# An LSTM over windows on Trainium2: hidden states stored by position modulo four, and eight three-position slots in place of six

**Profiler page.** One profiled execution on the slowest core, in us unless ns is written; L12 is line 12 of the kernel. 1 busy time (PEld: TensorE's weight loads), 2 busy tenths in 40 slices (PEclk: granted clock), 3 DMA queues, 4 the chain that ended last, 5 costly groups with the idle time before them and its releaser, 6 DMA issues.

```text
span 420.9 us, 5792 instructions
## 1 busy us (share of the span) xinstructions
PE 408.1 (97%) x2082; PEld 329.0 (78%) x2082; DVE 327.3 (78%) x720; ACT 292.3 (69%) x532; POOL 47.2 (11%) x61
## 2 busy tenths in 40 slices
PE   8999999999999999999999999999999999899982
PEld 8999899987777888999998888888777665344782
DVE  4677767678768877877777788879799797597895
ACT  1465566668766867667776655566789988794776
POOL 1830000000000000000000000000470000580400
PEclk9999999999999999999999999999999999999997
DMA  8330210000810000000000000000000000000036
GB/s 295 144 101 1 63 39 2 2 0 0 338 62 2 1 0 2 0 0 2 1 2 0 1 2 0 0 2 0 0 2 2 1 0 2 1 0 0 2 150 249
DMA packets 5931, 15.45 MB, mean 37 GB/s; under 512 B 784, under 2 KB 1296, under 8 KB 5520
## 3 DMA queue, kind: packets, MB, share of 16 engines
q1 hardware_dynamic: 5616, 14.83, 9.6%
q10 hardware_dynamic: 288, 0.26, 0.2%
HBM read 10.90 MB, written 4.19 MB: 36 GB/s over the span
## 4 chain that ended last, share of the span: by engine, by line
PE 61%; DVE 24%; ACT 11%; issue 2%; DMA 1%; DVEq 0%; ACTq 0%
PE bank L437 12%; PE bank L441 12%; PE bank L438 12%; PE bank L447 7%; PE bank L655 7%; PE bank L597 5%; DVE lnst L1289 3%; PE bank L571 3%; DVE cell L1062 2%; DVE hbuf L1075 2%; ACT gg L766 2%; DVE x_res L1096 2%; DVE ynat L986 2%; DVE gi L1060 2%; ACT gi L709 1%
## 5 line engine op out<-in xcount | busy, mean ns | idle before, releaser
L766 ACT ACTIVATE gg<-cell 128x512 f32<-128x512 f32 (+1 forms) x50 | 30.6, 613 | 58.8 <-DVE cell L1062 42.6
L437 PE MATMUL bank<-h_hi,lw_lo 128*128 128x512 f32 (+1 forms) x182 | 70.7, 388 | 0.0
L441 PE MATMUL bank<-h_lo,lw_hi 128*128 128x512 f32 (+1 forms) x182 | 70.6, 388 | 0.0
L438 PE MATMUL bank<-h_hi,lw_hi 128*128 128x512 f32 (+1 forms) x182 | 70.5, 388 | 0.0
L437 PE MATMUL bank<-hs_hi,lw_lo 128*128 128x512 f32 (+1 forms) x128 | 49.6, 388 | 0.2 <-DVE hs_hi L1088 0.2
L709 ACT ACTIVATE gi<-bank,lbias 128x512 f32<-128x512 f32 (+1 forms) x66 | 44.1, 668 | 8.2 <-PE bank L441 6.2
L441 PE MATMUL bank<-hs_lo,lw_hi 128*128 128x512 f32 (+1 forms) x128 | 49.1, 384 | 0.0
L438 PE MATMUL bank<-hs_hi,lw_hi 128*128 128x512 f32 (+1 forms) x128 | 48.9, 382 | 0.0
L709 ACT ACTIVATE go<-bank,lbias 128x512 f32<-128x512 f32 (+1 forms) x66 | 44.6, 676 | 0.0
L709 ACT ACTIVATE gg<-bank,lbias 128x512 f32<-128x512 f32 (+1 forms) x66 | 44.3, 671 | 0.0
L406 POOL TENSOR_SCALAR x<-x,lnsm 128x128 f32<-128x128 f32 x16 | 13.3, 843 | 275.1 <-DVE lnsm L1124 275.1
(11 more groups left out here) (135 smaller groups left out, 795.6 us busy)
## 6 DMA issues: line engine op xcount, KB each, us to landing
x_res<-xs_dram SPq DMA_DIRECT2D x2, 2048.0 KB, 11.0
out_dram<-x SPq DMA_DIRECT2D x16, 256.0 KB, 2.0
xt_in<-xT_dram SPq DMA_DIRECT2D x15, 256.0 KB, 3.5
lw_raw<-lw_dram SPq DMA_DIRECT2D x1, 1536.0 KB, 8.3
mats<-mats_dram SPq DMA_DIRECT2D x1, 384.0 KB, 5.2
lw_raw<-lw_dram SPq DMA_DIRECT2D x1, 256.0 KB, 5.0
xt_in<-xT_dram ACTq DMA_DIRECT2D x1, 192.0 KB, 3.7
mats<-mats_dram SPq DMA_DIRECT2D x1, 192.0 KB, 3.5
```

Source lines behind the costliest of these rows:

```text
L437: nc.tensor.matmul(out, lw_lo[:, wk, cols], hi, start=start, stop=False)
L438: nc.tensor.matmul(out, lw_hi[:, wk, cols], hi, start=False, stop=False)
L441: return nc.tensor.matmul(out, lw_hi[:, wk, cols], lo, start=False, stop=stop)
L766: nc.scalar.activation(gg[:, s, 0:n], cell[:, s, 0:n], ACT.Tanh).then_inc(w.tanh_ready, 1)
```

**Starting point.**

- time, median of 3 runs: 422.24 us (422.09 to 423.08)
- profiled execution: its time, its span: 423.09 us, 420.9 us
- granted TensorE clock, mean: 0.994 of full speed
- busy: PE, PEld, DVE, ACT, POOL: 408.1, 329.0, 327.3, 292.3, 47.2 us
- matmul instructions: 2082
- chain that ended last: PE 61%, DVE 24%, ACT 11%
- chain's lines L437, L438, L441 (split products): 12% each

**Task.**

```python
h = relu(einsum('ts,bsh->bth', adj, x @ Wg0 + bg0))       # B=64, T=128, H=128
h = relu(einsum('ts,bsh->bth', adj, h @ Wg1 + bg1))
for p in range(1, 5):                                     # windows of p positions
    nw = T // p
    wins = h[:, :nw * p, :].reshape(B * nw, p, H)
    last = lstm_last(Wih[p-1], Whh[p-1], bih[p-1], bhh[p-1], wins)   # i, f, g, o gates
    h = h.at[:, arange(nw) * p + (p - 1), :].set(last.reshape(B, nw, H))
x = layernorm(x + h)
# then: (adj + I) normalised, two linear layers with batch norm, residual, layernorm
```

**Patch.** Position t of h is stored at row `t % 4 * 32 + t // 4`. To this end the last graph product takes a copy of the adjacency with its columns in that order (`adj_rows`, one more transfer of 64 KB). A slot of two positions then reads 16 rows in succession, and so does a slot of four. The windows of three positions of a half are dealt out by the window's remainder by four, in slots of 11, 11, 10 and 10 windows (352 and 320 columns), whose rows lie three apart; there are eight such slots in place of six of 448 columns, and 28 steps per stream in place of 25. The residual `x_res` stays in the order of positions.

```diff
-WIN = {2: 16, 3: 14, 4: 16}
-SLOTS = (
-    ((2, 0, 0), (2, 0, 2), (2, 1, 0), (2, 1, 2), (3, 0, 0), (3, 0, 2), (3, 1, 1), (4, 0, 0), (4, 1, 0)),
-    ((2, 0, 1), (2, 0, 3), (2, 1, 1), (2, 1, 3), (3, 0, 1), (3, 1, 0), (3, 1, 2), (4, 0, 1), (4, 1, 1)),
-)
+ROWS = T // 4
+SLOTS = tuple(tuple([(2, half, s + 2 * c) for half in range(2) for c in range(2)]
+                    + [(3, half, s + 2 * c) for half in range(2) for c in range(2)]
+                    + [(4, half, s) for half in range(2)]) for s in range(2))
+def count(p, i):
+    return len(range(i, T // 3, 4)) if p == 3 else 16
+def first_row(p, i, j):
+    if p == 2:
+        return (2 * (i % 2) + j) * ROWS + i // 2 * 16
+    if p == 4:
+        return j * ROWS + i * 16
+    t = 3 * i + j
+    return t % 4 * ROWS + t // 4
...
 def sources(p, half, i):
-    first, last = i * WIN[p] * p, (i + 1) * WIN[p] * p - 1
-    size = WIN[p - 1] * (p - 1)
-    n = (T // (p - 1)) // WIN[p - 1]
-    return [slot_done(p - 1, half, k) for k in range(first // size, min(last // size, n - 1) + 1)]
+    if p == 3:
+        ends = sorted({(3 * i + j) % 4 // 2 for j in range(3) if (3 * i + j) % 2})
+        return [slot_done(2, half, e + 2 * c) for e in ends for c in range(2)]
+    return [slot_done(3, half, k) for k in range(4)]
...
         def windows(buf, p, half, i, j):
-            n = WIN[p] * p
-            return buf[:, half, i * n:(i + 1) * n, :].rearrange("p (w j) b -> p w j b", j=p)[:, :, j, :]
+            row, step = first_row(p, i, j), 3 if p == 3 else 1
+            return buf[:, half, row:row + step * (count(p, i) - 1) + 1:step, :]
-        def wb(ap, p):
-            return ap[:, 0:WIN[p] * HB].rearrange("p (w b) -> p w b", b=HB)
+        def wb(ap, n):
+            return ap[:, 0:n * HB].rearrange("p (w b) -> p w b", b=HB)
...
-            sp.dma_start(mats[:, NFIRST * P:], mats_d[:, NFIRST * P:]).then_inc(mats_in, 16)
+            sp.dma_start(mats[:, NFIRST * P:], mats_d[:, NFIRST * P:-P]).then_inc(mats_in, 16)
+            sp.dma_start(adj_rows[:, :], mats_d[:, -P:]).then_inc(rows_in, 16)
...
+                pe.wait_ge(rows_in, 16)
                 for q in range(Q):
                     pe.wait_ge(hw_ready, r * Q + q + 1)
-                    data_stationary(q, ynat, adjT, ag2_done)
+                    data_stationary(q, ynat, adj_rows[:, :], ag2_done)
...
-                    last = split_products(wb(bank[4 * s + c], p), ihw(p), gate, hi, lo, True, j == 0)
+                    last = split_products(wb(bank[4 * s + c], count(p, i)), ihw(p), gate, hi, lo, True, j == 0)
...
             def add_early(half, i):
                 dve.wait_ge(xres_in[half], 16)
-                for of, n in (slot_done(3, half, c) for c in range(3)):
+                for of, n in (slot_done(3, half, c) for c in range(4)):
                     dve.wait_ge(win[of].h_full, n)
-                V.tensor_tensor(early(x_res, half, i), early(x_res, half, i), early(hT, half, i),
-                                ALU.add).then_inc(early_sum, 1)
+                x_at, h_at = early(half, i)
+                V.tensor_tensor(x_at, x_at, h_at, ALU.add).then_inc(early_sum, 1)
```

More of the change, by code:

```diff
@@ L165, in build @@
         go = at("go", 168, [P, 2, NT])
+        adj_rows = at("adj_rows", 160, [P, P])
         cell = at("cell", 172, [P, 2, NT])
@@ L206, in build @@
         first_in, graph_in, mats_in, vecs_in = sem("first_in"), sem("graph_in"), sem("mats_in"), sem("vecs_in")
-        x_first = sem("x_first")
+        x_first, rows_in = sem("x_first"), sem("rows_in")
         lw_in = [sem("lw_in0"), sem("lw_in1")]
@@ L277, in windows, with last_positions, early @@
         def windows(buf, p, half, i, j):
-            n = WIN[p] * p
-            return buf[:, half, i * n:(i + 1) * n, :].rearrange("p (w j) b -> p w j b", j=p)[:, :, j, :]
-        def wb(ap, p):
-            return ap[:, 0:WIN[p] * HB].rearrange("p (w b) -> p w b", b=HB)
-        def early(buf, half, i):
-            return buf[:, half, i * 32:(i + 1) * 32, :].rearrange("p (w j) b -> p w j b", j=4)[:, :, 0:3, :]
+            row, step = first_row(p, i, j), 3 if p == 3 else 1
+            return buf[:, half, row:row + step * (count(p, i) - 1) + 1:step, :]
+        def wb(ap, n):
+            return ap[:, 0:n * HB].rearrange("p (w b) -> p w b", b=HB)
+        def last_positions(buf, half, i):
+            return buf[:, half, i * 64:(i + 1) * 64, :].rearrange("p (w j) b -> p w j b", j=4)[:, :, 3, :]
+        def early(half, i):
+            return (x_res[:, half, i * 32:(i + 1) * 32, :].rearrange("p (w j) b -> p j w b", j=4)[:, 0:3, :, :],
+                    hT[:, half, :, :].rearrange("p (j w) b -> p j w b", j=4)[:, 0:3, i * 8:(i + 1) * 8, :])
         def one_buf(n):
@@ L547, in window_step @@
                     for c, gate in enumerate(ALL_GATES):
-                        split_products(wb(bank[4 * s + c], p), hhw(p), gate, wb(hs_hi[:, s, :], p),
-                                       wb(hs_lo[:, s, :], p), False, True,
+                        split_products(wb(bank[4 * s + c], count(p, i)), hhw(p), gate,
+                                       wb(hs_hi[:, s, :], count(p, i)), wb(hs_lo[:, s, :], count(p, i)), False, True,
                                        None if c else (w.h_ready, k)).then_inc(w.gate_done, 1)
@@ L751, in window_gates @@
                 w = win[s]
-                p, _, _, j = STEPS[s][k]
-                n = WIN[p] * HB
+                p, _, i, j = STEPS[s][k]
+                n = count(p, i) * HB
                 if k == 0:
@@ L763, in window_tanh @@
                 w = win[s]
-                n = WIN[STEPS[s][k][0]] * HB
+                p, _, i, _ = STEPS[s][k]
+                n = count(p, i) * HB
                 act.wait_ge(w.cell_ready, k + 1)
@@ L1049, in step_cell @@
                 w = win[s]
-                p, _, _, j = STEPS[s][k]
-                n, before = WIN[p] * HB, gates_before(s, k)
+                p, _, i, j = STEPS[s][k]
+                n, before = count(p, i) * HB, gates_before(s, k)
                 c, i, f, g = (x[:, s, 0:n] for x in (cell, gi, gf, gg))
@@ L1067, in h_places @@
                     return tuple(windows(x, p, half, i, j) for x in (hT, h_hi, h_lo))
-                return tuple(wb(x[:, s, :], p) for x in (hbuf, hs_hi, hs_lo))
+                return tuple(wb(x[:, s, :], count(p, i)) for x in (hbuf, hs_hi, hs_lo))
             def step_full(s, k):
                 w = win[s]
-                p, _, _, _ = STEPS[s][k]
+                p, _, i, _ = STEPS[s][k]
                 dve.wait_ge(w.gate_read, gates_before(s, k + 1))
                 dve.wait_ge(w.tanh_ready, k + 1)
-                V.tensor_tensor(h_places(s, k)[0], wb(go[:, s, :], p), wb(gg[:, s, :], p),
+                V.tensor_tensor(h_places(s, k)[0], wb(go[:, s, :], count(p, i)), wb(gg[:, s, :], count(p, i)),
                                 ALU.mult).then_inc(w.h_full, 1)
@@ L1084, in step_parts @@
                     dve.wait_ge(xres_in[half], 16)
-                    x_at = windows(x_res, p, half, i, j)
+                    x_at = last_positions(x_res, half, i)
                     V.tensor_tensor(x_at, x_at, full, ALU.add).then_inc(w.h_ready, 1)
@@ L1373 @@
             [a(L0_gnn_Wg0), row(L0_gnn_bg0), adj.T, adj, a(L0_gnn_Wg1), row(L0_gnn_bg1),
-             a(L1_gnn_W1).T, w2], axis=1)),
+             a(L1_gnn_W1).T, w2, adj.T[:, np.arange(T).reshape(ROWS, 4).T.reshape(T)]], axis=1)),
         "lw": np.ascontiguousarray(np.concatenate([wT(L0_gnn_Wih), wT(L0_gnn_Whh)[:, 1:]], axis=1)),
```

**After the run.** The kernel needs nearly the same time, 0.26% more.

The changed kernel takes 423.44 us (423.05 to 424.57, 20 runs), the kernel before 422.32 us (421.80 to 423.53, 20 runs, taken beside it): a ratio of 1.0026, 95% interval 1.0019 to 1.0033.

The account below looks back on a forecast made before the run. It took TensorE's matmul starts to set the pace from about 94 to 310 us. Dense columns -2.7, shorter slots +2.6 and waits +0.3 us summed to about nothing: 422.4 us, range 420.4 to 425.8.

Parts of the forecast that it names:

- A total of nothing, 422.4 us and no move beyond 0.3%: Whole kernel: gains and costs about cancel, giving 422.4 us; chance 0.42 of staying within 0.3%.
- the two terms of TensorE's work: Window stage, distances between matmul starts: -2.7 us from dense columns and +2.6 us from shorter three-position slots.
- Dense columns save 2.4 to 3.1 us: Strided 512-column matmuls on h: 348 become dense, each 0.007 to 0.009 us shorter, 2.4 to 3.1 us less.
- Shorter slots cost 2.6 us by their starts: Three-position slots: 342 matmuls at 0.203 us become 456 at 0.158 us on average, 2.6 us more.
- Weight loads do not hold the short products up: Products of 352 and 320 columns: weight loading should not hold up starts 0.158 us apart.
- the rival in which they start 0.19 us apart (436 us): Shorter slots: weight loads don't overlap, 456 matmuls start 0.19 us apart, 14 us more, about 436 us; chance one in ten.
- Only some 0.3 us of waits open: Chain between steps: 0.3 us of clearance stays before the hs_hi matmul; a few waits add some 0.3 us in all.
- the claim that TensorE sets the pace of the whole stage: From about 94 to 310 us, TensorE's matmuls start one behind the other; VectorE and ScalarE stay below it.
- The milder way to the slower side: a wait of 0.4 us per short step, some 3 us: Steps of the shorter slots: a wait of 0.4 us each, some 3 us slower; no chance of its own given.
- The extra transfer at the start was to hide: Kernel start: the extra 64 KB transfer should hide, with no term in the sum.

**Why the total was right, and its terms were not.**

The main cause of the outcome: in the window stage, from the first to the last window product, the change did shorten TensorE's own work (the sum of the usual distances between its starts) by 3.3 us, but TensorE's work did not set the end at the transitions between steps. There ScalarE and VectorE read the gates and make the next state (cell, tanh, h and its two parts) while TensorE is busy with the other stream, and with less of that work to cover them TensorE waited 4.2 us more (2.9 us before, 7.1 us after). When one operation of VectorE was cut to a quarter of its columns, which touches nothing of TensorE, the waiting fell to 1.4 us and the changed kernel from 423.4 to 417.3 us; the kernel before, with the same cut, fell only from 422.3 to 420.6 us.

Point by point, as the prediction put it:

- **A total of nothing, 422.4 us and no move beyond 0.3%.** Measured 423.44 us, 0.26% slower. That the total held was luck: the two terms of TensorE's work came out 3.2 us better than forecast, and the waits 3.9 us worse.
- **Dense columns save 2.4 to 3.1 us.** Mechanism right, size too low. With dense columns alone TensorE's work in the stage shrinks by 3.8 us; the strided 512-column matmuls went from 0.238 us on average to 0.227. The prediction had read 0.237 and 0.228 from one stretch of rows.
- **Shorter slots cost 2.6 us by their starts.** Mis-sized: with the eight shorter slots alone they cost 0.5 us. The prediction drew a line through 512 and 448 columns and put 352 and 320 columns at 0.164 and 0.151 us; they take 0.160 and 0.1467. Its own 0.025 us for 64 columns would have given 0.166 and 0.153 and a cost of 3.2 us, so a slip in the sum brought it nearer. An error of 0.004 us per matmul is 2 us over 456 matmuls, and the starts it read are printed to 0.01 us.
- **Weight loads do not hold the short products up.** Right. Loads last 0.188 us each in the profile, and the 320-column products start 0.1467 us apart; the rival in which they start 0.19 us apart (436 us) is dead.
- **Only some 0.3 us of waits open.** This is the step that failed: 4.2 us opened. The prediction opened with the claim that TensorE sets the pace of the whole stage, since its matmuls start one behind the other. But a matmul lasts 0.4 us in the profile and the next starts after 0.23, so rows without a gap, and a busy share near 100%, hide waits up to the difference. It then measured the clearance at one transition, in the three-position slots, and at the state's first part only. The 21 matmuls that cover it shrank by 0.9 us, as forecast, but 0.12 us of the 0.69 was left instead of 0.3, so the chain had become shorter by some 0.3 us, not by 0.6. And the second part, hs_lo, comes one operation later, had 0.44 us of clearance, and was late. At two-position and four-position steps it did not look, and there TensorE already ran into waits before the change.
- **The milder way to the slower side: a wait of 0.4 us per short step, some 3 us.** It came, but smaller: waiting at the products of the shorter slots grew by 1.4 us. The other 2.8 us opened at the 512-column products of the two-position and four-position steps, where the prediction looked for none.

That TensorE met waits at those steps before the change stands in the old trace. A transition between two-position steps in the kernel before (all engines; the bracket is idle time and what ended it):

```profile
128.65 0.43 DVE L1088 CAST hs_hi<-hbuf 128x512 fp32r<-128x512 f32 x1
...
129.13 0.50 PE L437 MATMUL bank<-hs_hi,lw_lo 128*128 128x512 f32 x1 [0.23 <-DVE hs_hi L1088]
```

and in the changed kernel:

```profile
127.59 0.43 DVE L1115 CAST hs_hi<-hbuf 128x512 fp32r<-128x512 f32 x1
...
128.07 0.50 PE L462 MATMUL bank<-hs_hi,lw_lo 128*128 128x512 f32 x1 [0.44 <-DVE hs_hi L1115]
```

In both kernels TensorE starts 0.05 us after the part is written. The 21 matmuls before it became some 0.01 us shorter each, and the idle time grew by 0.21 us. At the four-position steps the state is ready in time in both kernels but for one transition of the changed one; there TensorE waits for ScalarE to read the gates and free their banks, once before (0.20 us of idle time) and three times after (0.22, 0.34 and 0.35 us). With dense columns alone 2.5 of the 3.8 us saved came back as waiting; with shorter slots alone 1.6 us of waiting came in, as a shorter slot covers less time with 21 matmuls while VectorE's operations shrink by less than their columns (an addition or product takes 0.62 us at 448 and 0.52 at 352).

The extra transfer at the start was to hide, and nothing of it shows: with it the first window product comes at 92.8 and 93.0 us, without it at 92.9 to 94.8 us in four kernels, one profile each.

**What to carry to other kernels.**

Where two streams take turns so that one covers the other's dependent operations, a gain on the covering engine counts only as far as the covered chain is shorter: look at every kind of transition for how long before its use the awaited operand is ready, and take the last operand (here the low part), not the first. A busy share of a pipelined engine cannot show this; distances between starts, and the idle time ahead of weight loads with its releaser, can. And make the covered chain shorter first: the same layout loses 1.1 us with the long chain and gains 3.3 us with the short one (made short here by leaving work out).

**What the runs showed of the hardware.**

- Stride of the moving operand. A 512-column float32r operand of sixteen runs of 32 elements, 256 or 512 bytes from run to run, made matmuls start 0.238 us apart on average (0.233 to 0.244) against 0.227 for dense columns. Runs of the same length three rows (384 bytes) apart cost nothing that shows: in the changed kernel's three-position slots, strided and compact products of 320 columns both start 0.147 us apart. Why is open.
- Column count. From 512 to 320 dense or three-row columns the distance fell from 0.227 to 0.1467 us, 0.00042 us per column, with 0.013 us left over if the line is drawn on to zero columns, at a granted clock of 1.00 from 92 to 311 us, the full 2.4 GHz level. At 352 columns 0.160 us lies on this line; at 448 columns 0.203 us lies 0.003 above it, strided and compact alike, which no run explains. The Trainium skill, "TensorE: Matmul & The Clock Gate", section "Back-to-back issue gap", gives N/2.4 + 2.5 ns for an isolated gap: the slope agrees, the constant is larger here. The same section of the Trainium skill gives a sustained 131 ns at 512 columns, which no product of these kernels reaches: the shortest distance at 512 columns is 224 ns.
- After a wait the loss is more than the wait. Behind the wait at 128.07 us of the changed kernel the starts are 0.34, 0.38 and 0.34 us apart where 0.227 is normal. The second of these distances holds a wait of its own, for hs_lo. The other two are 0.11 us too long, and so is the distance behind a wait at 352 columns (0.26 us, at 168.87) and at 320 columns (0.26 us, at 195.44): the extra does not shrink with the columns. Some 20 distances of the changed kernel's stage are 0.10 to 0.12 us too long in this way, about 2 us of its 7.1 us of waiting. The rows suggest a reason:

```profile
128.79 0.19 PEld L466 LDWEIGHTS bank<-hs_lo,lw_hi 128*128 128x128 f32 x1 [0.43 <-DVE hs_lo L1117]
128.79 0.50 PE L466 MATMUL bank<-hs_lo,lw_hi 128*128 128x512 f32 x1
...
129.13 0.40 PE L462 MATMUL bank<-hs_hi,lw_lo 128*128 128x512 f32 x1
129.13 0.19 PEld L463 LDWEIGHTS bank<-hs_hi,lw_hi 128*128 128x128 f32 x1
```

The product that waited starts in the same instant as its own weight load and lasts 0.50 us; elsewhere a load starts with the product before it, as the load of L463 at 129.13 us, and a product lasts 0.40. That the uncovered load is the price was not tested by a run of its own.
